# Attention with experts on one core: the row maxima turned by VectorE in blocks of 32 queries of four heads

**Trace summary.** How to read it: one execution, slowest core, us unless ns; L and a number is a source line. 1 busy time by engine, 2 the same in 40 slices (tenths; PEclk the granted TensorE clock), 3 DMA queues, 4 the chain that set the end, 5 groups by cost and what they waited for, 6 DMA issues and landing times.

```text
span 626.9 us, 21092 instructions
## 1 busy us (share of the span) xinstructions
PE 551.6 (88%) x7707; PEld 336.3 (54%) x7707; DVE 504.5 (80%) x1156; ACT 440.5 (70%) x756; POOL 320.9 (51%) x581
## 2 busy tenths in 40 slices
PE   3769999899999999999999999968886997899970
PEld 2222344454454454454454444523876886899960
DVE  5878999899999899899899898887565574565687
ACT  5682688788888788888788888868543442457671
POOL 1633010144566676776676676771356456455570
PEclk9989999999999999999999999989998898799995
DMA  6299400210310310410310400111322122232645
GB/s 186 71 295 322 121 11 10 67 42 10 84 31 23 98 36 22 106 29 22 105 29 23 113 21 22 27 40 32 75 78 64 56 74 83 61 87 68 202 135 172
DMA packets 49877, 49.44 MB, mean 79 GB/s; under 512 B 15617, under 2 KB 44337, under 8 KB 49057
## 3 DMA queue, kind: packets, MB, share of 16 engines
q1 hardware_dynamic: 42256, 36.89, 21.4%
q0 software_dynamic: 4320, 9.38, 4.6%
q10 hardware_dynamic: 3200, 1.84, 1.0%
HBM read 29.40 MB, written 17.10 MB: 74 GB/s over the span
## 4 chain that ended last, share of the span: by engine, by line
PE 52%; SPq 12%; DVE 8%; DMA 7%; issue 6%; POOL 6%; another core or an unknown queue 3%; ACT 3%; DVEq 1%; POOLq 0%; ACTq 0%
PE ps L1058 11%; PE ps L1091 11%; PE ps L1102 10%; PE ps L1171 8%; PE ps L1182 8%; SPq L959 5%; DMA Q<-max_parts 4%; SPq L949 2%; DVE neg_max L1399 2%; POOL h_sorted L813 2%; PE ps L1129 1%; DMA k_parts<-parts 1%; SPq L152 1%; ACT parts L1325 1%
## 5 line engine op out<-in xcount | busy, mean ns | idle before, releaser
L1399 DVE TENSOR_REDUCE neg_max<-ps 128x1 f32<-128x512 f32 x512 | 324.0, 684 | 34.5 <-PE ps L1058 32.9
L1274 ACT ACTIVATE P<-ps,zero 128x1024 f32<-128x1024 f32 x256 | 279.9, 1118 | 63.3 <-PE ps L1091 59.3
L1058 PE MATMUL ps<-K,Q 128*32 128x512 bf16 x2048 | 193.8, 382 | 4.3 <-DVE neg_max L1399 3.7
L1091 PE MATMUL ps<-Q,K 128*32 128x512 bf16 x2048 | 156.0, 381 | 12.8 <-DMA Q<-max_parts 6.3
L1102 PE MATMUL ps<-P,V 128*32 128x256 f32 x2048 | 156.4, 382 | 0.4 <-ACT P L1274 0.4
L1626 POOL DMA_INDIRECT y_rows<-P,to_now x71 | 71.8, 1011 | 86.3 <-DVE P L1458 43.5
L1325 ACT ACTIVATE parts<-ps,parts 128x128 f32<-128x128 f32 x228 | 63.9, 381 | 59.0 <-PE ps L1171 22.2
L1058 PEld LDWEIGHTS ps<-K,Q 128*32 128x32 bf16 x2048 | 54.4, 96 | 71.9 <-DVE neg_max L1399 24.3
L1091 PEld LDWEIGHTS ps<-Q,K 128*32 128x32 bf16 x2048 | 52.7, 97 | 69.6 <-ACT P L1274 13.2
L1102 PEld LDWEIGHTS ps<-P,V 128*32 128x32 f32 x2048 | 60.9, 110 | 48.7 <-issue 1.9
L813 POOL DMA_INDIRECT h_sorted<-diag,slot x64 | 65.5, 1023 | 33.7 <-POOL max_parts L79 15.7
(11 more groups left out here) (242 smaller groups left out, 566.6 us busy)
## 6 DMA issues: line engine op xcount, KB each, us to landing
Q<-q_parts SPq DMA_DIRECT2D x24, 384.0 KB
xs<-h_sorted SPq DMA_DIRECT2D x71, 72.0 KB
W<-w_t SPq DMA_DIRECT2D x2, 2048.0 KB, 11.1
q_parts<-parts SPq DMA_DIRECT2D x8, 384.0 KB, 4.0
Q<-y_rows SPq DMA_DIRECT2D x6, 512.0 KB
diag<-att_u SPq DMA_DIRECT2D x128, 16.0 KB
Q<-max_parts SPq DMA_DIRECT2D x96, 4.0 KB
out<-Q SPq DMA_DIRECT2D x6, 256.0 KB, 2.3
```

Of the source, the lines that this page charges most:

```text
L1058: ins = eng.matmul(ring_bank(*unit)[QUAD * q:QUAD * (q + 1), :], Q[buffer_of(g)][:, g % NG * G + j, at:at + QUAD], K[buffer_of(g)][:, 0, : ...
L1091: ins = eng.matmul(to, K[p][:, 1, at:at + QUAD], Q[p][:, first:first + 2, some], start=True, stop=True, tile_position=(0, QUAD * q))
L1274: nc.scalar.activation(P[s % 2][:, :, HALF * u:HALF * (u + 1)], bank(2 * u, 2).rearrange("p (j t) -> p j t", j=G), ACT.Exp, bias=zero[:], ...
L1399: eng.tensor_reduce(neg_max[g % 2][:, j * T + s:j * T + s + 1], ring_bank("maximum", g, s, j), AX.X, ALU.max, negate=True).then_inc(ring_u ...
```

**Starting point.**

| what | value |
|---|---|
| time, median of 3 runs | 632.69 us (631.82 to 635.67) |
| the profiled execution | 629.06 us, span 626.9 us |
| busy TensorE matmul / VectorE / ScalarE / GpSimd | 88% / 80% / 70% / 51% of the span |
| 208.0 to 254.4 us, one batch of the loop: the same four | 45.22 / 41.80 / 39.02 / 31.83 us of 46.40 |
| TensorE's granted clock there | 1.00 |

**Computes.**

```python
mod = (silu(c) @ wmod).reshape(8, 6, 1, -1)          # sa, ca, ga, sb, cb, gb; ga and gb kept off zero
h = layernorm(x) * (1 + ca) + sa
q = (h @ Wq.T).reshape(B, S, 16, 8).transpose(0, 2, 1, 3); k = h @ Wk.T; v = h @ Wv.T
att = softmax(einsum("bhqd,bkd->bhqk", q, k) / sqrt(8)) @ v
x = x + ga * att
h = layernorm(x) * (1 + cb) + sb
top2 = top_k(h @ router_w.T, 2)                       # softmax of the two values are the weights
x = x + gb * sum_over_top2(weight * (gelu(h @ w1[e].T + b1[e]) @ w2[e].T + b2[e]))
```

**Patch.** The maxima of one reduction are now those of 32 queries of each of four heads (head q on partitions 32q to 32q+31) and not 128 queries of one head. They are written to every second column of a 128x32 tile, and VectorE turns that tile in blocks of 32x32 with one instruction, right after the fifth reduction of a group. TensorE's turn and ScalarE's copy go; the split works on 128x32 and not 16x128, and the shift's DMAs read 64 partitions of 32 elements. The turned sums get a ring unit of their own. Maxima run 28 units ahead of the scores and not 32. On the sync queue the shift goes ahead of the regrouping, and the loads of the next batch follow in one piece. The modulation rows are made in 16 products of 256 columns and not 8 of 512. In the last groups VectorE's routing of the seventh batch comes after the last maxima, four units into group 30.

```diff
-        neg_max = [sb(f"neg_max{p}", [128, G * T]) for p in (0, 1)]
-        neg_max_T = [sb(f"neg_max_T{p}", [G * T, 128]) for p in (0, 1)]
-        max_parts = [sb(f"max_parts{p}", [G * T, 3, 128], BF16) for p in (0, 1)]
+        neg_max = [sb(f"neg_max{p}", [128, QUAD]) for p in (0, 1)]
+        neg_max_T = [sb(f"neg_max_T{p}", [128, QUAD]) for p in (0, 1)]
+        max_parts = [sb(f"max_parts{p}", [128, 3, QUAD], BF16) for p in (0, 1)]
...
+        LEAD = 2 * G * T - G
+        ROW_HALVES_AT = (6, 7, 9, 10, 12, 13, 14, 15, 17, 18, 20, 21, 23, 24, 26, 27)
+        def place_of(n):
+            return n // (G * T), n // G % T, n % G
+        def ahead_of_scores(g, s, j):
+            return place_of((g * T + s) * G + j + LEAD)
...
-                        eng.dma_start(Q[buffer_of(g)][at:at + 1, heads_of(g), :], max_parts[g % 2][:, blk, :]).then_inc(shift_loaded[g % 2], 16)
+                        eng.dma_start(Q[buffer_of(g)][at:at + 1, heads_of(g), :], max_parts[g % 2][0:128:2, blk, :]).then_inc(shift_loaded[g % 2], 16)
...
-                    refill = g % NG == 0 and 2 <= b < B
-                    if refill:
-                        eng.wait_ge(pv_done, START + g * T * 2)
-                        load_operands(eng, b, b % 2, batch_loaded, 0, 1)
-                    if 0 < g < GROUPS - 2:
-                        regroup(g - 1)
                     if g + 1 < GROUPS:
                         shift(g + 1)
-                    if g == GROUPS - 2:
+                    if 0 < g < GROUPS - 1:
                         regroup(g - 1)
-                    if refill:
-                        load_operands(eng, b, b % 2, batch_loaded, 1, 3)
+                    if g % NG == 0 and 2 <= b < B:
+                        eng.wait_ge(pv_done, START + g * T * 2)
+                        load_operands(eng, b, b % 2, batch_loaded)
...
-                        at = 128 * s + QUAD * q
-                        ins = eng.matmul(ring_bank(*unit)[QUAD * q:QUAD * (q + 1), :], Q[buffer_of(g)][:, g % NG * G + j, at:at + QUAD],
+                        at = QUAD * (s * G + j)
+                        ins = eng.matmul(ring_bank(*unit)[QUAD * q:QUAD * (q + 1), :], Q[buffer_of(g)][:, g % NG * G + q, at:at + QUAD],
...
-                    eng.transpose(ring_bank("maxima turned", g)[0:G * T, 0:128], neg_max[g % 2][:], ident).then_inc(ring_full, 1)
...
-                    eng.matmul(bank(b % 4), ones, diag[:, b, :, :].rearrange("p k d -> p (k d)"), start=True, stop=True).then_inc(row_done, 1)
+                    eng.matmul(bank(b % 4)[:, 2 * D * half:2 * D * (half + 1)], ones,
+                               diag[:, b, 2 * half:2 * half + 2, :].rearrange("p k d -> p (k d)"), start=True, stop=True).then_inc(row_done, 1)
...
-                            if s == 0 and j == 1 and g + 1 < GROUPS:
-                                turn_maxima(g + 1)
...
-                    nc.scalar.copy(neg_max_T[g % 2][:], ring_bank("maxima turned", g)[0:G * T, 0:128]).then_inc(ring_copied, 1)
...
+                    at = 2 * (s * G + j)
+                    eng.tensor_reduce(neg_max[g % 2][:, at:at + 1], ring_bank("maximum", g, s, j), AX.X, ALU.max,
...
+                def turn_maxima(g):
+                    wait_taken(eng, "maximum", g, T - 1, G - 1)
+                    if g >= 2:
+                        eng.wait_ge(max_split, START + (g - 1) * 4)
+                    eng.transpose(neg_max_T[g % 2][:], neg_max[g % 2][:]).then_inc(max_turned, 1)
...
+                            if s == 1 and j == 0 and g + 2 < GROUPS:
+                                turn_maxima(g + 1)
+                            if (g, s, j) == (GROUPS - 2, 0, 3):
+                                turn_maxima(g + 1)
+                                seventh_routed()
...
-                    wait_taken(eng, "maxima turned", g)
+                    eng.wait_ge(max_turned, START + g + 1)
```

More of the change, by code:

```diff
@@ L49 @@
     stat_own var_done var1_done std_done var2_done rstd2_own max_split x1_own first_done mix_own sum_done recip_done lower_set gap_own first_xn kv_out vt_done
-    tail_sum late_loaded0 late_loaded1 late_loaded2 late_loaded3 late_loaded4 late_loaded5 late_loaded6 late_loaded7
+    tail_sum pad_set max_turned late_loaded0 late_loaded1 late_loaded2 late_loaded3 late_loaded4 late_loaded5 late_loaded6 late_loaded7
 """
@@ L502, in adaln_block @@
         att = [sb(f"att{p}", [128, T, D]) for p in (0, 1)]
-        neg_max = [sb(f"neg_max{p}", [128, G * T]) for p in (0, 1)]
-        neg_max_T = [sb(f"neg_max_T{p}", [G * T, 128]) for p in (0, 1)]
-        max_rest = [sb(f"max_rest{p}", [G * T, 128]) for p in (0, 1)]
-        max_parts = [sb(f"max_parts{p}", [G * T, 3, 128], BF16) for p in (0, 1)]
+        neg_max = [sb(f"neg_max{p}", [128, QUAD]) for p in (0, 1)]
+        neg_max_T = [sb(f"neg_max_T{p}", [128, QUAD]) for p in (0, 1)]
+        max_rest = [sb(f"max_rest{p}", [128, QUAD]) for p in (0, 1)]
+        max_parts = [sb(f"max_parts{p}", [128, 3, QUAD], BF16) for p in (0, 1)]
         att_u = [sb(f"att_u{p}", [128, S]) for p in (0, 1)]
@@ L608, in adaln_block @@
         PIECES = CHUNK[1] * T
-        tail_sum = sem("tail_sum")
+        tail_sum, pad_set, max_turned = sem("tail_sum"), sem("pad_set"), sem("max_turned")
         late_loaded = [sem(f"late_loaded{n}") for n in range(PIECES)]
@@ L628, in adaln_block @@
         TURN_LATE, LOGITS_LATE = (GROUPS - 1, 1, 1), (GROUPS - 1, 2, 3)
+        LEAD = 2 * G * T - G
[4 more added lines that the diff above has]
+            return place_of((g * T + s) * G + j + LEAD)
         def ring_order():
-            units = [("maximum", 0, n // G, n % G) for n in range(G * T)] + [("maxima turned", 0)]
-            units += [("maximum", 1, n // G, n % G) for n in range(G * T)]
+            units = [("maximum", *place_of(n)) for n in range(LEAD)]
             for g in range(GROUPS):
@@ L636, in ring_order @@
                     for j in range(G):
-                        if g + 2 < GROUPS:
-                            units.append(("maximum", g + 2, s, j))
-                        if s == 0 and j == 1 and g + 1 < GROUPS:
-                            units.append(("maxima turned", g + 1))
+                        if ahead_of_scores(g, s, j)[0] < GROUPS:
+                            units.append(("maximum", *ahead_of_scores(g, s, j)))
+                        if s == 1 and j == 1 and batch_at(g, 1) is not None:
+                            units.append(("sums turned", batch_at(g, 1)))
                         if s == 1 and j == 3 and batch_at(g, 1) is not None:
@@ L653, in ring_order @@
             return units
-        COPIED = ("maxima turned", "sums turned", "heads turned", "rows turned", "ranks")
+        COPIED = ("sums turned", "heads turned", "rows turned", "ranks")
         IN_LOOP, EARLY = range(LAST - 1), range(CHUNK[0] - 1)
@@ L1110, in turn_sums @@
                     wait_free(eng, "sums turned", b)
-                    sums_turned(eng, b, ring_bank("sums turned", b)).then_inc(ring_full, 1)
+                    for t in range(T):
+                        ins = eng.transpose(ring_bank("sums turned", b)[:, NH * t:NH * (t + 1)], sums_T[b % 2][:, 128 * t:128 * (t + 1)],
+                                            ident[0:NH, 0:NH])
+                    ins.then_inc(ring_full, 1)
                 def turn_heads(b):
@@ L1119, in turn_heads, with modulation_row @@
                     ins.then_inc(ring_full, 1)
-                def modulation_row(b):
+                def modulation_row(b, half):
                     if b == 0:
@@ L1188, in _ @@
                 eng.wait_ge(v_copied, START + B - 1)
[L1189 to L1196, removed]
+                for n in range(LEAD):
+                    if n in ROW_HALVES_AT:
+                        at = ROW_HALVES_AT.index(n)
+                        modulation_row(at // 2, at % 2)
+                    maximum(*place_of(n))
                 eng.wait_ge(row_out, START + B)
@@ L1201, in _ @@
                         for j in range(G):
-                            if g + 2 < GROUPS:
-                                maximum(g + 2, s, j)
+                            if ahead_of_scores(g, s, j)[0] < GROUPS:
+                                maximum(*ahead_of_scores(g, s, j))
                             if j % 2 == 0:
                                 scores(g, s, j // 2)
+                            if s == 1 and j == 1 and batch_at(g, 1) is not None:
+                                turn_sums(batch_at(g, 1))
                             if s == 1 and j == 3 and batch_at(g, 1) is not None:
@@ L1284, in normalize_row, with sums_out @@
                                          scale=rstd2[:, n:n + 1]).then_inc(xn2_done, 1)
-                def copy_sums(b, turned):
+                def sums_out(b):
+                    wait_full(eng, "sums turned", b)
                     if b >= 2:
                         eng.wait_ge(recip_done, START + b - 1)
[L1289 to L1297, removed]
```

(48 more changed lines are left out.)

**Outcome.** Change in run time: +0.95%.

| | before | after |
|---|---|---|
| time, median | 631.55 us (629.66 to 635.67) | 639.1 us (632.45 to 645.0) |
| ratio | 1 | 1.0095, 95% interval 1.0068 to 1.0122 |
| profiled execution, span | 629.06, 626.9 us | 629.42, 627.6 us |
| 208.0 to 254.4 us, one batch of the loop before: TensorE, VectorE, ScalarE, GpSimd busy | 45.22, 41.80, 39.02, 31.83 us | 42.80, 40.07, 36.54, 28.45 us |

The kernel became slower by about 1%, 6 to 8 us. The ratio compares the mean times without the changed kernel's longest run (645.0 us), which counts as a slow one; the quotient of the medians is 1.012. The profiled execution of after, 629.42 us, is the shortest of all its executions: it shows the pattern, not the full loss.

The account below looks back on a forecast made before the run. TensorE, close to full, and VectorE were taken to pace the attention loop, GpSimd to set the end. Gains of 13 + 2.5 - 0.3 = 15 us, about 13 trusted, gave 619.5 us, range 611 to 630.

Parts of the forecast that it names:

- The shift lands about 2 us earlier and most of the waits go: Attention loop, group heads: shift expected about 2 us earlier than before, removing most of 16.4 us of TensorE's waits.
- the sum: Whole kernel: 13 us from the loop plus 2.5 at its start less 0.3 at the end, 15, about 13 trusted.
- These waits are 16.4 us, and TensorE frees 24: TensorE over 320 us: shift waits 10.9 us before weight loads plus 5.5 before matmuls; with 7.8 of turning, 24 freed.
- VectorE's room falls to 22 us, and 60% of it, 13 us, is the loop's gain: Attention loop: 28 turns of about 0.3 us cut VectorE's idle 29.9 to about 22 us; 60% counted as gain, 13 us.
- The turn comes some 2 us later, which the earlier shift outweighs: Each group: turn waits for five maxima, some 2 us later; shift goes about 3.2 us ahead on the sync queue.
- Four maxima fewer before the loop start it 2.5 us sooner: Before the attention loop: four fewer maxima at 0.63 us each start the loop 2.5 us sooner.
- The end loses 0.3 us: End, set by GpSimd's chain to the first expert tile: split about 1.8 us later, shorter splits give back about 1.5.
- GpSimd's order as the way to slower: Later turn holds up GpSimd's split, routing and following shifts: 0.3 us in 28 groups, 641 us; slower by over 1% 0.10.
- The new order of the sync queue is good: Sync queue: shift ahead of the five regroup stores, about 3.2 us earlier there, claimed as a gain.

**Why the prediction was wrong.**

The kernel became 1% slower where 2% faster was forecast. The main cause: the later turn of the maxima, after the fifth reduction of a group, delays everything that the sync queue does behind the shift; the load of the next batch, now in one piece and last in line, comes so late that the shift of the batch's third group of heads lands behind its data. (The shift is the turned maxima of a group, stored into Q by three small DMAs; the scores of the group wait for it.) The time that TensorE's matmuls stood still for the shift rose from 5.5 to 13.1 us between 100 and 420 us. With nothing changed but the load in two pieces, a third of it ahead of the shift, the kernel took 620.86 us, 0.9865 of the time before against 1.0095: the collision costs 2.3%, about 14 us. With the load in one piece but most of its bytes left out, it took 621.83 us, 0.9866.

- *The shift lands about 2 us earlier and most of the waits go.* Right for three groups of four, wrong for the fourth. A step is the time from the turn of one group's maxima to the next. Between the turns of groups 4 and 28 the steps outside the third groups took 13.1 us less (207.7 to 194.6 us), and the six steps at the third groups took 15.4 us more (69.4 to 84.8 us). This is the step that failed: the sum counted what the new order brings forward on the sync queue (the shift, ahead of five regroup stores) and put at nothing what it sends to the back, the load. Before the change, the load's last DMAs were issued from 214.96 to 216.08 us, 5.7 us ahead of the next shift (221.74 us); after it, the last one goes out directly ahead of that shift (214.86 and 215.27 us).
- *These waits are 16.4 us, and TensorE frees 24.* The 16.4 us added 10.9 us of the weight loads and 5.5 us of the matmuls. They are the same stops seen on two rows: all eight matmul waits end where a wait of the weight load ends. Matmuls had stood still for 5.5 us, so with the turns (7.8 us) TensorE had some 13 us to free and not 24.
- *VectorE's room falls to 22 us, and 60% of it, 13 us, is the loop's gain.* The turn was cheaper than the sum had it, 0.20 and not 0.3 us. But VectorE's idle time ahead of its reductions rose from 29.9 to 37.0 us. That the other steps gained 13.1 us, about the sum's 13, is luck: these waits can be at most 5.5 us of it, and the sum's 13 stood for the whole loop. The new order of the sync queue alone gave 8.2 us of it, the rest of the change alone 4.1 us. With the load in two pieces the loop between these turns gained 8.8 us in all, and the kernel 1.35% and not the 2% forecast.
- *The turn comes some 2 us later, which the earlier shift outweighs.* The delay was weighed against the shift alone. It acts on the whole queue. With the lead of 32 and the turn after the first reduction, the load still in one piece, the kernel took 613.22 us, 0.975 of the time before; with only the turn moved back to the fifth reduction it took 631.69 us, 1.0026. The place of the turn is worth 2.8%.
- *Four maxima fewer before the loop start it 2.5 us sooner.* The first scores of group 0 came at 64.61 us, and at 65.65 before: 1.0 us. The lead was also what forced the turn to be late, since the maxima of the next group are complete only four steps into the group.
- *The end loses 0.3 us.* The last four maxima fall into a slow stretch of TensorE at the start of group 30, and VectorE's routing of the seventh batch stands behind them: it began at 417.66 us, where it had begun at 411.17 us. Counted from the turn of group 28, the first product of the expert tiles came 1.2 us later than before (60.6 and 59.4 us). With those four maxima taken earlier, and the collision left in, the kernel took 634.75 us, a ratio of 1.003 and not 1.0095, some 4 us less. The end as a whole did not lose against the kernel before in the profiled executions: from that turn to the last instruction it took 249.5 us before and 248.8 us after. So its share of the loss is not settled.
- *GpSimd's order as the way to slower.* Not what happened: GpSimd waited 81.9 us for turned maxima between 100 and 420 us, and 52.9 us before, but the steps outside the third groups became shorter. It was the engine that waited, and not one that held others up there.
- *The new order of the sync queue is good.* By itself it was: put alone into the kernel before, it took 624.75 us, 0.9934. Undone in the changed kernel, it gave 628.27 us, a ratio of 1.000. The new order and the rest of the change are each harmless or a gain alone, and only the two together lose.

What stays open is how the loss is spread over executions. The profiled one of the changed kernel was the shortest of 23, 629.42 us against 629.06 us before; between the turns of groups 4 and 28 it lost 2.4 us (277.0 to 279.4 us), and its waits of up to 3.2 us at the third groups left the granted clock at 1.00. Over all 23 the time goes with the granted clock, averaged over the program: the ten executions at 0.956 to 0.968 took 629.42 to 637.5 us, the thirteen at 0.943 to 0.954 took 638.82 to 645.0 us. What a fall of the clock costs shows in the kernel with the last four maxima taken early, which has the same loop up to these maxima. In its profiled execution the clock fell behind the waits of three third groups, and these three steps took 50.2 us where they took 44.3 us in the changed kernel; only 1.2 us of the difference are longer waits. The other three took 40.4 and 40.5 us. That the same falls make the long executions of the changed kernel was not shown, since only its shortest one has a trace. With the load in two pieces no matmul waited for the shift between 100 and 420 us, and four executions took 620.49 to 621.11 us.

**What to carry to other kernels.**

When a queue is reordered, price what goes to the back as well as what comes forward: write down, for each transfer behind the moved one, when it is issued, when its data ends, and which small urgent transfer comes next. A small transfer that an engine waits for should not be issued while a bulk load of several microseconds is in flight; start part of the load earlier, or make the event that opens the queue come sooner. And a shorter lead of a producer is not free when a later step is tied to its last item: four steps of about 0.7 us (194.6 us over 18 groups of 16 steps) moved a whole chain of DMAs.

**What the runs showed of the hardware.**

A transfer of 12 KB took about 7 to 9 us from its issue to its use behind a load, with traffic of up to 189 GB/s, on the same issuing queue (issued 215.27, used at 224.23 us) and from another engine's queue (issued 217.69, used at 225.03 us, after the DMA share had fallen from 0.47 to 0.01). Before the change, ahead of most of the load, it took 3.6 us (issued 210.49, used at 214.09 us, DMA share 0.09 from 211 to 213 us). The Trainium skill, "DMA: Bandwidth & Descriptors", section "Issuing engines are not separate DMA queues", says that DMAs started by the scalar, sync or gpsimd engine run on the same 16 DMA engines and interleave; these traces agree as far as the place of issue did not help, while how the engines share their time was not shown.

A wait of TensorE can cost more than its length. In the kernel with the last four maxima taken early, TensorE began its last work before a wait at 224.58 us and went on at 228.20 us; the granted clock then was 0.50, the level of 1.2 GHz, from 229 to 231 us, and 1.00 again from 233 us on, and groups of matmuls that took 0.60 us took 1.08. In the profiled execution of the changed kernel a wait of 3.21 us (against 3.23 us) was followed by a granted clock of 1.00. After waits of 2.2 to 3.9 us the clock fell at seven heads in three variants, and after waits of 2.5 and 3.1 us it stayed at 1.00 in others. Which of the two a run gets was not under control here.
